# Row-maximum join of an attention stage: one VectorE reduction, or eight GpSimd column operations

**Trace summary.** The page is one execution under the profiler, slowest core; times in us unless marked ns, Lnnn a source line. Parts: engine busy times, 40 slices in busy tenths (PEclk is TensorE's granted clock), DMA queues, the critical chain, the costliest instruction groups (busy, mean ns, idle before and its releaser), DMA issues.

```text
span 468.1 us, 10176 instructions
## 1 busy us (share of the span) xinstructions
PE 426.7 (91%) x3798; PEld 188.6 (40%) x3798; DVE 402.1 (86%) x607; ACT 357.4 (76%) x547; POOL 129.9 (28%) x283
## 2 busy tenths in 40 slices
PE   2797699999899999999999999999999869999996
PEld 1443122222222222222222222222253757798895
DVE  4869499999989999999999999999965368788677
ACT  1543488998889988898989989899878327577882
POOL 5805867322331211222121211222121011123310
PEclk9978599999999999999999999999999788999999
DMA  5134000221302213122031230211000100000003
GB/s 153 27 45 66 1 5 8 36 29 19 38 10 37 29 16 38 16 31 36 13 37 21 27 39 12 36 23 23 7 4 5 39 0 11 18 18 19 6 1 90
DMA packets 20449, 12.75 MB, mean 27 GB/s; under 512 B 8073, under 2 KB 17329, under 8 KB 20401
## 3 DMA queue, kind: packets, MB, share of 16 engines
q1 hardware_dynamic: 17680, 11.11, 15.7%
q0 software_dynamic: 2432, 0.41, 0.6%
q10 hardware_dynamic: 288, 0.59, 0.4%
HBM read 3.37 MB, written 1.05 MB: 9 GB/s over the span
## 4 chain that ended last, share of the span: by engine, by line
PE 39%; DVE 33%; SPq 13%; DMA 4%; POOL 4%; issue 3%; ACT 3%; DVEq 0%; ACTq 0%; POOLq 0%
DVE tile_max L662 27%; PE ps L1098 9%; PE ps L982 8%; SPq L287 5%; PE ps L1109 5%; PE ps L968 5%; SPq L289 4%; PE ps L950 4%; DMA QS<-q_parts 3%; SPq L302 2%; PE ps L896 2%; ACT probs L569 2%; DMA x_sb<-in_L_attn_qkv_dram 1%; PE ps L1084 1%; PE ps L1032 1%
## 5 line engine op out<-in xcount | busy, mean ns | idle before, releaser
L662 DVE TENSOR_REDUCE tile_max<-ps 128x2 f32<-128x1024 f32 x256 | 296.4, 1216 | 17.1 <-PE ps L950 16.8
L569 ACT ACTIVATE probs<-ps 128x1024 f32<-128x1024 f32 x341 | 265.0, 808 | 37.1 <-PE ps L968 32.0
L982 PE MATMUL ps<-probs,VS 128*9 128x256 f32 x2048 | 143.7, 383 | 0.0
L968 PE MATMUL ps<-QS,KS 51*128 51x512 bf16 x512 | 136.5, 386 | 2.6 <-DVE bout_bc L755 1.1
L950 PE MATMUL ps<-KS,QS 48*128 48x512 bf16 x512 | 120.2, 393 | 12.5 <-DVE tile_max L662 3.6
L982 PEld LDWEIGHTS ps<-probs,VS 128*9 128x9 f32 x2048 | 39.5, 90 | 78.9 <-issue 52.1
L968 PEld LDWEIGHTS ps<-QS,KS 51*128 51x128 bf16 x512 | 34.3, 94 | 66.8 <-issue 34.6
L396 POOL DMA_DIRECT2D QS<-max_rows x64 | 35.7, 559 | 89.0 <-ACT max_rows L547 88.8
L950 PEld LDWEIGHTS ps<-KS,QS 48*128 48x128 bf16 x512 | 25.6, 94 | 80.8 <-DVE tile_max L662 46.5
L386 POOL TENSOR_TENSOR max_parts<-neg_max,zeros 128x8 bf16<-128x8 f32 x32 | 6.4, 198 | 131.8 <-DVE neg_max L669 131.8
L602 ACT ACTIVATE h2T<-ps,b2T 128x512 f32<-128x512 f32 x32 | 21.7, 690 | 17.0 <-PE ps L1098 16.9
(11 more groups left out here) (120 smaller groups left out, 285.0 us busy)
## 6 DMA issues: line engine op xcount, KB each, us to landing
attnT<-o_sb SPq DMA_DIRECT2D x128, 8.0 KB
KS<-k_parts SPq DMA_DIRECT2D x30, 48.0 KB
QS<-q_parts SPq DMA_DIRECT2D x30, 48.0 KB
x_sb<-in_L_attn_qkv_dram SPq DMA_DIRECT2D x4, 256.0 KB, 5.3
QS<-max_rows POOLq DMA_DIRECT2D x64, 3.0 KB, 2.1
w<-in_L_ffn_w_dram SPq DMA_DIRECT2D x16, 64.0 KB, 2.0
sums<-o_sb SPq DMA_DIRECT2D x64, 2.0 KB
out_dram<-xg SPq DMA_DIRECT2D x4, 256.0 KB, 2.4
```

Of the source, the lines that this page charges most:

```text
L569: nc.scalar.activation(probs[:, first % NH:first % NH + wide, :], ps[:, bank:bank + wide, :], ACT.Exp, scale=SCALE).then_inc(probs_rdy, wide)
L662: nc.vector.tensor_reduce(tile_max[:, (i // KT) % 4, i % KT, :], ps[:, bank:bank + 2, :], AX.X, ALU.max).then_inc(tile_done, 1)
L968: mm(ps[:, ST0 + h % 3, :], KS[r:r + ROWS, slot, kt * P:(kt + 1) * P], QS[r:r + ROWS, slot, half * HALF:(half + 1) * HALF], start=True, st ...
L982: ins = mm(ps[c * 32:c * 32 + D + 1, AV, 0:QW], VS[:, 2 * n + a, kt, 0:D + 1], probs[:, (2 * i + a) % NH, q * QW:(q + 1) * QW], start=(kt ...
```

**Old kernel.**

- median of 3 runs: 472.73 us (471.25 to 473.4)
- the profiled execution: 469.93 us, span 468.1 us
- granted TensorE clock, mean of the span: 0.96
- PE busy: 426.7 us (91%)
- DVE busy: 402.1 us (86%)
- ACT busy: 357.4 us (76%)
- POOL busy: 129.9 us (28%)

**Reference program.**

```python
x = L0_attn_qkv                                   # (2, 1024, 128)
h = _layernorm(x) * (1 + ca) + sa
# attention: 16 heads, D = 8
proj = h @ w_in + b_in
q, k, v = jnp.split(proj, 3, axis=2)
scores = jnp.einsum('bshd,bthd->bhst', q, k) * scale
attn = jax.nn.softmax(scores, axis=-1)
out = jnp.einsum('bhst,bthd->bshd', attn, v).reshape(B, S, E)
x = x + ga * (out @ w_out + b_out)
h = _layernorm(x) * (1 + cb) + sb
x = x + gb * _L0_ffn_ref(h, ...)                  # 8 experts, 3 layers each
```

**Change tried.** The join is no longer a VectorE reduction over the two key halves. The tile maxima are now negated as they are written (line 662's reduction gets `negate=True`), and GpSimd joins them with a minimum: two heads times four query tiles make eight `tensor_scalar` operations on one column each, whose scalar operand is the other half's column. GpSimd waits on the last of the eight, then splits as before. GpSimd now waits for the round's eight tile maxima instead of for the join, and VectorE's wait for a free buffer stands ahead of each tile's maximum from the fifth round on.

```diff
             def split_max(u):
                 s = u % 4
-                pool.wait_ge(max_rdy, u + 1)
+                pool.wait_ge(tile_done, (u + 1) * KT)
                 if u >= 4:
                     pool.wait_ge(maxT_mm, u - 3)
+                for a in range(2):
+                    for q in range(GT):
+                        ins = nc.gpsimd.tensor_scalar(neg_max[:, s, a, q:q + 1], tile_max[:, s, q, a:a + 1],
+                                                      tile_max[:, s, GT + q, a:a + 1], None, ALU.min)
+                link(ins)
                 hi, mid, lo = (max_parts[:, s, :, part, :] for part in range(PARTS))
...
             def max_tile(i):
                 dve.wait_ge(smax_mm, i + 1)
                 bank = SMAX0 + 2 * (i % 2)
+                if i >= 4 * KT:
+                    dve.wait_ge(parts_rdy, i // KT - 3)
                 nc.vector.tensor_reduce(tile_max[:, (i // KT) % 4, i % KT, :], ps[:, bank:bank + 2, :],
-                                        AX.X, ALU.max).then_inc(tile_done, 1)
-
-            def max_join(u):
-                dve.wait_ge(tile_done, (u + 1) * KT)
-                if u >= 4:
-                    dve.wait_ge(parts_rdy, u - 3)
-                nc.vector.tensor_reduce(neg_max[:, u % 4, :, :], tile_max[:, u % 4, :, :].rearrange("p (k q) a -> p a q k", k=2),
-                                        AX.X, ALU.max, negate=True).then_inc(max_rdy, 1)
+                                        AX.X, ALU.max, negate=True).then_inc(tile_done, 1)
...
             for i in range(STEPS):
                 max_tile(i)
-                if i % KT == KT - 1:
-                    max_join(i // KT)
```

**Estimate beforehand.** It took the attention stage as bound by four nearly full engines, VectorE leading, with the chain partly through SyncE's stack loads. 472.7 us, less 2 for the join, plus 0.5 for late rounds, made 471.2 us; range 465.5 to 481 us.

**Effect.** Change in run time: +2.2%.

| | before | after |
|---|---|---|
| median of 6 runs each, side by side | 472.92 us | 482.75 us |
| ratio after to before | | 1.0225 (95%: 1.019 to 1.0259) |
| span of the profiled execution | 468.1 us | 481.0 us |
| VectorE busy | 402.1 us | 398.1 us |
| GpSimd busy | 129.9 us | 196.2 us |

The account below looks back on a forecast made before the run.

Parts of the forecast that it names:

- the 0.5 us charged for rounds whose parts come late: Ahead of TensorE's transposition: the delay just about uses up the slack, so late rounds cost 0.5 us in all.
- the price of a column operation: On GpSimd: an estimated 0.2 us each, 1.6 us for eight, set below the 0.25 us of each of four small copies.
- the room: Between the parts being ready at 207.39 us and TensorE taking them at 208.77 us: 1.38 us.
- What is taken off VectorE: The join leaves VectorE: 0.2 us a round, 6.4 us at most over 32 rounds, about a third showing, 2 us.
- SyncE's issue of the next pair's twelve loads: In some head pairs the chain runs through SyncE's issue of the next stacks and their landing; row scores start behind it.
- four engines as nearly full: In the attention stage four engines are nearly full, VectorE leading with eight maxima and one join in about 9.5 us.
- a delay of 1.4 us: On GpSimd: 1.6 us of column operations plus 0.07 us of wait, less 0.26 us for join and handover.
- The slower case that the prediction named: Columns of 0.25 us or more: transposition 0.4 us late in most rounds, about 10 us, near 481 us; chance of slower 0.30.

**Why the prediction was wrong.**

It forecast 471.2 us, 0.3% faster, and 465.5 to 481 us as its range. The kernel takes 482.75 us where the one before takes 472.92 us. The main cause: eight column operations take GpSimd 2.04 us a round where VectorE's join took 0.17 us, so the three bf16 parts into which GpSimd splits the maxima come 1.9 us later, and TensorE, which reaches their transposition in a fixed place of its order, stands still there. Its matmuls waited 17.0 us there over the span, against 4.3 us before; with one GpSimd operation on the whole 128x8 block instead, VectorE's relief kept, that wait was 4.8 us and the time 471.67 us.

The term of the sum that failed is the 0.5 us charged for rounds whose parts come late: it measured 10 to 11 us, the 9.8 us of the slowdown or the 11.1 us above the kernel with one block operation. Two steps behind it were wrong, the price of a column operation (point 2) and the room, taken from one round for all (point 3).

1. *What is taken off VectorE: right in size, wrong in worth.* The prediction put the join at 0.2 us of each round, 6.4 us in all, and expected 2 us of it to show. With the join off VectorE and a single block operation on GpSimd, the ratio to the kernel before was 0.9996 (0.9959 to 1.0033), a gain of 1.9 us at the most. VectorE's idle time ahead of the tile maxima rose from 17.1 to 23.6 us, 6.5 us, about what the joins had filled. A likely reason, not tested by a run of its own, is that another limit was near: the chain of waits (the work that ended last, followed back to what released it) already went partly through SyncE's issue of the next pair's twelve loads, as the prediction saw. With the joins gone SyncE's share of it rose from 13% to 17% while VectorE's fell from 33% to 17%, and TensorE's row scores waited 6.2 us for those loads instead of 2.9 us. The prediction also counted four engines as nearly full in this stage. Of the compute engines the trace shows three: from 80 to 340 us VectorE was busy 254 us, TensorE 251 us, ScalarE 234 us, and GpSimd 60 us.

2. *The price of a column operation: the first step that failed.* The prediction took 0.2 us each, an estimate that it set below the 0.25 us of four small copies, and so a delay of 1.4 us against 1.38 us of room. The eight took 2.04 us, 0.255 us each, and the delay is 1.87 us. A column of one element was no cheaper than a block: the neighbouring operations on 128x8 take 0.20 us, 0.28 us from start to start with the wait between them. From start to start the four copies stood about 0.24 us apart ((0.99 - 0.28) / 3) and the columns 0.25 us ((2.04 - 0.27) / 7); the price below both stood on no row. The Trainium skill, "Perfetto Trace Analysis", GPSIMD Engine Instruction, advises to time GpSimd by the start-to-start spacing of consecutive instructions. The trace agrees: the profile reports 0.273 us for one column in the mean, more than the 0.25 us at which they follow each other.

3. *The room: read in one round and taken for all; the second step that failed.* The 1.38 us were those of a round in the middle. In rounds 1 and 4 (of 0 to 31) there was none: there GpSimd comes to the split late, behind its other work, and TensorE already waited for the parts before the change. So even the 1.4 us that the prediction expected would have cost more than its 0.5 us, an estimated 2 x 1.4 = 2.8 us in these two rounds. With column operations in the first six rounds alone, and one block operation in the others, the kernel took 7.1 us more than with the block operation everywhere; with them in the other 26 rounds alone it took 4.2 us more. Together this is about the 11.1 us by which the changed kernel stands above the one with the block operation. So by these medians more than half of the loss lies in under a fifth of the rounds.

4. *The slower case that the prediction named.* It said that columns of 0.25 us or more make the transposition late by 0.4 us in most rounds, and the time near 481 us. The condition came true, and the mechanism is this one. That the total came near is in part luck, as the loss isn't spread evenly: with the columns in the last 26 rounds alone the matmul waited 6.4 us more than with the block operation, about 0.4 us in each of 15 more rounds, and the time rose by 4.2 us; the rest came from the first six rounds, which this case did not set apart. It had been given a chance of 0.30; the row that priced small GpSimd operations at 0.25 us should have made it the likeliest case.

5. *That it is the room, and not the operations as such.* Four column operations behind the block operation in the last 26 rounds, 1.1 us of delay against at least 1.23 us of room, added nothing (470.73 us, ratio to the kernel before 0.9966, 0.9929 to 1.0002). Eight in the same rounds cost 4.2 us; sixteen made the kernel 559.8 us in the one execution measured. Eight column operations on GpSimd with the join left on VectorE made 486.96 us, so neither the negated writes nor VectorE's new waits are to blame. VectorE's tile maxima took 1,216 ns before and 1,218 ns after, so GpSimd's longer work didn't slow them either.

The Trainium skill, "GPSIMD Engine Reference", Engine selection, sends an elementwise maximum on a tile to VectorE rather than to GpSimd. The trace agrees for this join: one reduction took VectorE 0.17 us, the eight column operations that stand for it took GpSimd 2.04 us.

In the profiled executions TensorE's clock adds to the loss in the first rounds. Up to round 5 its matmuls waited 10.0 - 4.3 = 5.7 us longer for the parts, while round 5's join came 6.6 us later. Between the transpositions of rounds 1 and 2, where TensorE had no wait for the parts, it ran as many matmuls in 15.14 us after the change as in 13.38 us before, 1.76 us longer. Its mean granted clock in that stretch was 0.59 of full speed, between its levels of 1.2 and 2.4 GHz and nearer the lower, behind a standstill of 6.27 us, against 0.71 behind one of 3.94 us before. (Window, its length, TensorE's busy time and matmuls; the clock is the third number from the end.) Before, then after:

```profile
51.38:64.76 13.38, 12.59 (x101) 3.41 (x102) 9.84 (x10) 9.31 (x13) 9.07 (x14) 0.71 0.01 3
53.34:68.48 15.14, 14.67 (x101) 3.69 (x102) 9.75 (x9) 9.52 (x13) 11.09 (x22) 0.59 0.01 2
```

The clock doesn't carry the whole difference. Two executions of the changed kernel with a mean clock of 0.957 took 479.78 and 480.56 us; those of the kernel before with 0.958 to 0.960, run beside the experiments, took 469.5 to 470.56 us, about 10 us less. What stays open is how much the clock adds in the other executions: no run holds it fixed, and with the columns in the first six rounds alone ten executions lie between 476.92 us (clock 0.951) and 482.69 us (0.936).

**What to carry to other kernels.**

Work that leaves a busy engine for an idle one is paid in latency: count the steps between its input and the instruction that waits for its output in another engine's fixed order, and measure the room there in every phase of the loop, the first rounds above all, where the idle engine may not be idle. Price small operations by the start-to-start spacing of the nearest small ones in the trace, and not below it, since splitting a block into columns multiplies that price. And before crediting the relief, look at what the chain of waits does next to the engine relieved: here its free time came back as idle time of the same size.

**What the runs showed of the hardware.**

- A narrower operation on GpSimd was not a shorter one: a 128x1 operation with a column as scalar operand took 0.255 us in a row of eight, an operation of two 128x8 tensors 0.20 us (0.28 us from start to start with the wait for the one before).
- Standstills of about 2 to 3 us in each round went with a lower granted TensorE clock: 0.87 in the mean from 90 to 420 us with sixteen column operations, against 0.99 from 90 to 340 us with one block operation. Over the whole span the matmuls with the values (`attend`) took 429 ns in the mean against 385 ns. With eight column operations, where the standstills behind the first rounds are about 0.4 us, the clock from 90 to 340 us was 1.00.
